# Turning the normalised rows by DMA transposes of 16-bit halves in an attention and feed-forward layer

**Profile.** The page is one execution under the profiler, slowest core; times in us unless marked ns, Lnnn a source line. Parts: engine busy times, 40 slices in busy tenths (PEclk is TensorE's granted clock), DMA queues, the critical chain, the costliest instruction groups (busy, mean ns, idle before and its releaser), DMA issues.

```text
span 1778.9 us, 45434 instructions
## 1 busy us (share of the span) xinstructions
PE 1760.4 (99%) x18909; PEld 1583.8 (89%) x18909; DVE 1521.7 (86%) x3483; ACT 829.3 (47%) x1493; POOL 364.1 (20%) x303
## 2 busy tenths in 40 slices
PE   9999999999999999999999999998999999999999
PEld 7888989989999899989999899977889898989888
DVE  7898989989899899989898889998777778787875
ACT  4444444444444544444444544444454545445453
POOL 1000111101110111101110111102434343434443
PEclk9999999999999999999999999999999999999999
DMA  6122113211221112311121112211221211111110
GB/s 237 49 61 60 38 37 80 54 37 38 43 66 38 37 39 58 98 38 37 43 67 37 38 38 55 55 49 47 73 72 48 72 52 68 60 60 60 60 60 36
DMA packets 107700, 102.02 MB, mean 57 GB/s; under 512 B 65748, under 2 KB 67560, under 8 KB 107496
## 3 DMA queue, kind: packets, MB, share of 16 engines
q1 hardware_dynamic: 107480, 99.11, 19.6%
q10 hardware_dynamic: 16, 0.00, 0.0%
HBM read 48.77 MB, written 34.60 MB: 47 GB/s over the span
## 4 chain that ended last, share of the span: by engine, by line
PE 94%; DVE 5%; issue 1%; ACT 0%; DVEq 0%; ACTq 0%
PE bank L1341 64%; PE lvl L1341 9%; PE bank L1448 3%; PE bank L1349 3%; PE bank L1455 3%; PE bank L1447 3%; PE lvl L1416 3%; PE bank L1439 1%; PE lvl L1399 1%; PE lvl L1434 1%; PE lvl L1428 1%; PE bank L1674 0%; PE bank L1667 0%; DVE xk L1000 0%; DVE K L931 0%
## 5 line engine op out<-in xcount | busy, mean ns | idle before, releaser
L133 POOL TENSOR_TENSOR ln_rs<-ln_ve,mhalf 128x2 f32<-128x2 f32 x64 | 82.8, 1293 | 865.5 <-DVE ln_ve L128 865.5
L1341 PE MATMUL bank<-hT_hi,wq_hi 128*128 128x256 f32 x512 | 148.2, 289 | 1.4 <-DVE hT_lo L759 1.2
L407 POOL COPY og_halves<-og 128x1024 uint16<-128x1024 uint16 x60 | 65.6, 1093 | 407.5 <-DVE og L956 407.5
L1341 PE MATMUL bank<-hT_hi,wk_hi 128*128 128x256 f32 x512 | 148.2, 289 | 0.0
L1341 PE MATMUL bank<-xk_hi,fk_hi 128*128 128x256 f32 x512 | 145.1, 283 | 0.6 <-DVE xk_lo L1013 0.6
L1341 PE MATMUL bank<-hT_hi,wq_lo 128*128 128x256 f32 x512 | 144.9, 283 | 0.0
L1341 PE MATMUL bank<-hT_lo,wk_hi 128*128 128x256 f32 x512 | 144.9, 283 | 0.0
L1341 PE MATMUL bank<-xk_hi,fk_lo 128*128 128x256 f32 x512 | 144.9, 283 | 0.0
L1341 PE MATMUL bank<-xk_lo,fk_hi 128*128 128x256 f32 x512 | 144.9, 283 | 0.0
L1341 PE MATMUL bank<-hT_lo,wq_hi 128*128 128x256 f32 x512 | 144.8, 283 | 0.0
L1341 PE MATMUL bank<-hT_hi,wk_lo 128*128 128x256 f32 x512 | 144.7, 283 | 0.0
(11 more groups left out here) (234 smaller groups left out, 5754.0 us busy)
## 6 DMA issues: line engine op xcount, KB each, us to landing
xs<-in_L_attn_x SPq DMA_DIRECT2D x32, 512.0 KB, 3.9
x_scratch<-xs SPq DMA_DIRECT2D x32, 512.0 KB, 3.4
xs<-x_scratch SPq DMA_DIRECT2D x32, 512.0 KB, 3.6
out<-xs SPq DMA_DIRECT2D x31, 512.0 KB, 2.8
mod_raw<-in_L_wmod SPq DMA_DIRECT2D x6, 1024.0 KB, 7.3
raw_q<-in_L_attn_wq SPq DMA_DIRECT2D x2, 512.0 KB, 4.9
raw_k<-in_L_attn_wk SPq DMA_DIRECT2D x1, 1024.0 KB, 5.8
raw_v<-in_L_attn_wv SPq DMA_DIRECT2D x1, 1024.0 KB, 6.7
```

What stands on the lines that cost most here:

```text
L133: pool.tensor_tensor(out=ln["rs"][:, :], in0=ln["ve"][:, :], in1=mhalf[:, :], op=ALU.pow).then_inc(ln["rstd"], 1)
L407: pool.tensor_copy(halves[:, ch, :].rearrange("p (two e) -> p two e", two=2), og[n % 2][:, ch, :].bitcast(U16).rearrange("p (e two) -> p t ...
L1341: last = pe.matmul(dst, lhs(a, s), rhs(b, s), start=(t == 0), stop=(t == len(terms) - 1))
```

**Starting point.**

- time, median of 3: 1782.2 us (1780.37 to 1782.49)
- the profiled execution: 1780.5 us, span 1778.9 us
- TensorE products busy: 1760.4 us, 99% of the span
- TensorE weight loads: 1583.8 us, 89%
- VectorE (DVE): 1521.7 us, 86%
- ScalarE (ACT): 829.3 us, 47%
- GpSimd (POOL): 364.1 us, 20%
- chain of waits that ended last: TensorE 94%, VectorE 5%
- granted TensorE clock: 0.999 of full speed

**Task.**

```python
def _layernorm(x, axis=-1, eps=1e-05):
    m = jnp.mean(x, axis=axis, keepdims=True)
    v = jnp.var(x, axis=axis, keepdims=True)
    return (x - m) / jnp.sqrt(v + eps)
...
    mod = (_silu(L0_c) @ L0_wmod).reshape(L0_c.shape[0], 6, 1, -1)
    sa, ca, ga, sb, cb, gb = (mod[:, 0], mod[:, 1], mod[:, 2], mod[:, 3], mod[:, 4], mod[:, 5])
    ga = (2 * (ga >= 0) - 1) * jnp.maximum(jnp.abs(ga), 0.25)
    gb = (2 * (gb >= 0) - 1) * jnp.maximum(jnp.abs(gb), 0.25)
    h = _layernorm(x, axis=-1) * (1 + ca) + sa
    x = x + ga * _L0_attn_ref(h, L0_attn_wq, L0_attn_wk, L0_attn_wv, L0_attn_wo, L0_attn_wg1, L0_attn_wg2, L0_attn_norm_w)
    h = _layernorm(x, axis=-1) * (1 + cb) + sb
    x = x + gb * _L0_ffn_ref(h, L0_ffn_W_r, L0_ffn_W_k, L0_ffn_W_v, L0_ffn_mu_r, L0_ffn_mu_k)
    return x
```

```python
        q = jax.nn.silu(x @ wq)
        k = jax.nn.sigmoid(x @ wk)
        v = x @ wv
        f = 1.0 - k
...
        out = _gla_scan(qr, kr, v4, g)
        out = out.reshape(Bx, Tx, E)
        gate = jax.nn.sigmoid(x @ wg1 @ wg2)
        out = out * gate
        mu = jnp.mean(out, axis=-1, keepdims=True)
        var = jnp.mean(jnp.square(out - mu), axis=-1, keepdims=True)
        out = (out - mu) * jax.lax.rsqrt(var + EPS) * norm_w
        return out @ wo
```

```python
            x_prev = jnp.concatenate([jnp.zeros((B, 1, C), x.dtype), x[:, :-1, :]], axis=1)
            xr = mu_r * x + (1.0 - mu_r) * x_prev
            xk = mu_k * x + (1.0 - mu_k) * x_prev
            r = jax.nn.sigmoid(jnp.einsum('btc,dc->btd', xr, W_r))
            k = jnp.einsum('btc,dc->btd', xk, W_k)
            k_act = jnp.square(jax.nn.relu(k))
            out = r * jnp.einsum('btc,dc->btd', k_act, W_v)
```

**Modification.** For attention blocks 8 to 31 and feed-forward blocks 3 to 31 TensorE no longer turns the normalised rows. GpSimd copies each chunk of `xn` into two planes of 16-bit halves, a DMA transpose on the SyncE queue turns the planes, and ScalarE copies them together into float32 words again, then scales and shifts from SBUF. VectorE takes the statistics and the normalising of these blocks earlier in its order, and ScalarE, from feed-forward block 3, makes the input of block m + 1 ahead of its work on block m. The comparison of f with 0.5 gets another scratch tile. The load of W_r is issued later (`LAST - 1` instead of `BPB + 2`), as its place is used by the new tiles.

```diff
--- before.py
+++ after.py
@@ -143,6 +143,22 @@
 
 def fresh(n):
     return n % BPB == 0
+
+
+FIRST_TURN = 8
+
+
+def by_dma(n):
+
+    return FIRST_TURN <= n < NB or n >= NB + 3
+
+
+def dma_before(n):
+    return sum(by_dma(j) for j in range(n))
+
+
+def pe_before(n):
+    return n - dma_before(n)
 
 
 def closing(n):
@@ -241,6 +257,8 @@
         halves = at("og_halves", [P, NC, 2 * E], 186, U16)
         halvesT = at("og_halves_turned", [P, NC, 2 * KT, P], 182, U16)
         raw_o2 = at("raw_o2", [P, KT, E], 190)
+        xn_halves = at("xn_halves", [P, NC, 2 * E], 198, U16)
+        xn_halvesT = at("xn_halves_turned", [P, NC, 2 * KT, P], 202, U16)
 
         raw = {name: at(f"raw_f{name}", [P, KT, E], kb) for name, kb in (("k", 190), ("r", 198), ("v", 190))}
         F = {name: [at(f"f{name}_{part}", [P, KT, E], kb + 8 * i, F32R) for i, part in enumerate(("hi", "lo"))]
@@ -254,10 +272,15 @@
         r = at("r", [P, NC, E], 150)
         ka = [at(f"ka_{part}", [P, KT, TB], 190 + 4 * i, F32R) for i, part in enumerate(("hi", "lo"))]
         xr = [at(f"xr_{part}", [P, KT, TB], 198 + 4 * i, F32R) for i, part in enumerate(("hi", "lo"))]
+        f_halves = at("f_halves", [P, NC, 2 * E], 174, U16)
+        f_halvesT = at("f_halves_turned", [P, NC, 2 * KT, P], 160, U16)
+        xnT = at("xn_turned", [P, NC, KT, P], 170)
         KK, RR, FV, TT = (bank[4], bank[5]), (bank[2], bank[3]), (lbank[1], lbank[0]), (bank[0], bank[1])
 
         mm = {n: sem(ctx, f"mm_{n}") for n in ("t1", "q", "k", "v", "g1", "gate", "lvl", "kt", "o", "ds", "t2", "wo",
                                                "fk", "fr", "fv")}
+        xn_halved, xn_joined = (sem(ctx, n) for n in ("xn_halved", "xn_joined"))
+        xn_turned = [sem(ctx, f"xn_turned{n}") for n in range(NC)]
         h_full, q_sig, k_f, v_sb, g1_hi, gate_sb, kt_sb, ogt_hi, merged_act, qf_sb = (
             sem(ctx, n) for n in ("h_full", "q_sig", "k_f", "v_sb", "g1_hi", "gate_sb", "kt_sb", "ogt_hi", "merged_act", "qf_sb"))
         h_hi, q_sb, qodd, f_eq, f_sb, level, merged, g1_lo, ogt_lo, s_mid, s_new, og_sb, sto_s, varo, ve_o = (
@@ -336,6 +359,18 @@
                 mod_load(GA)
                 mod_load(GB)
 
+                def turn_rows(n, ch):
+
+                    sp.wait_ge(xn_halved, NC * dma_before(n) + ch + 1)
+                    wait(sp, xn_joined, NC * (dma_before(n) - 1) + ch + 1)
+                    sp.dma_start_transpose(xn_halvesT[:, ch, :, :], xn_halves[:, ch, :]).then_inc(xn_turned[ch], 16)
+
+                def turn_f(n, ch):
+
+                    sp.wait_ge(xn_halved, NC * dma_before(n) + ch + 1)
+                    wait(sp, xn_joined, NC * (dma_before(n) - 1) + ch + 1)
+                    sp.dma_start_transpose(f_halvesT[:, ch, :, :], f_halves[:, ch, :]).then_inc(xn_turned[ch], 16)
+
                 def turn_og(n, ch):
 
                     sp.wait_ge(og_halved, 2 * n + ch + 1)
@@ -351,6 +386,9 @@
                         wait(sp, x_out[n % 2], 16 * (n // 2))
                         sp.wait_ge(ln["stat"], n + 1)
                         ln_load(sp, ln, xf if n + 2 < NB else x2d, n + 2)
+                    if NB + 2 < n + 1 < 2 * NB:
+                        for ch in range(NC):
+                            turn_f(n + 1, ch)
                     if n == 0:
                         sp.wait_ge(wo_centred, 1)
                         sp.dma_start(wod.rearrange("(k p) n -> p k n", p=P), w_raw["o"][:, :, :]).then_inc(wo_saved, 16)
@@ -366,11 +404,15 @@
                         rows_in(raw_o2, wod, wo2_in)
                     if n == BPB + 2:
                         sp.wait_ge(w_lo["o"], 2 * KT)
-                        for name in "kr":
-                            rows_in(raw[name], env["W_" + name], raw_in[name])
+                        rows_in(raw["k"], env["W_k"], raw_in["k"])
                     if n == LAST - 1:
+                        sp.wait_ge(xn_joined, NC * dma_before(NB))
+                        rows_in(raw["r"], env["W_r"], raw_in["r"])
                         sp.wait_ge(fw_lo["k"], KT)
                         sp.dma_start(raw["v"][:, :, :], env["W_v"].rearrange("(k p) n -> p k n", p=P)).then_inc(raw_in["v"], 16)
+                    if n + 2 < NB and by_dma(n + 2):
+                        for ch in range(NC):
+                            turn_rows(n + 2, ch)
                     if n < LAST - 1:
                         turn_og(n, 0)
                     if n > 0:
@@ -407,11 +449,21 @@
                     pool.tensor_copy(halves[:, ch, :].rearrange("p (two e) -> p two e", two=2),
                                      og[n % 2][:, ch, :].bitcast(U16).rearrange("p (e two) -> p two e", two=2)).then_inc(og_halved, 1)
 
+                def xn_split(n, ch):
+
+                    pool.wait_ge(ln["xn_ready"], n + 1)
+                    wait(pool, xn_turned[ch], 16 * dma_before(n))
+                    pool.tensor_copy(xn_halves[:, ch, :].rearrange("p (two e) -> p two e", two=2),
+                                     xn[:, ch, :].bitcast(U16).rearrange("p (e two) -> p two e", two=2)).then_inc(xn_halved, 1)
+
                 def attention_body(n):
                     if n > 0:
                         og_split(n - 1, 1)
                         rstd_o(n - 1)
                     ln_rstd(pool, ln, mhalf, n + 2)
+                    if by_dma(n + 2) and n + 2 < NB:
+                        for ch in range(NC):
+                            xn_split(n + 2, ch)
                     if n < LAST - 1:
                         og_split(n, 0)
 
@@ -425,11 +477,24 @@
                     for ch in range(NC):
                         add3(0, ch)
 
+                def f_split(n, ch):
+
+                    pool.wait_ge(ln["xn_ready"], n + 1)
+                    wait(pool, xn_turned[ch], 16 * dma_before(n))
+                    pool.tensor_copy(f_halves[:, ch, :].rearrange("p (two e) -> p two e", two=2),
+                                     xn[:, ch, :].bitcast(U16).rearrange("p (e two) -> p two e", two=2)).then_inc(xn_halved, 1)
+
                 def ffn_body(m):
                     if m + 2 < NB:
                         ln_rstd(pool, ln, mhalf, NB + m + 2)
+                    if 1 < m < NB - 2:
+                        for ch in range(NC):
+                            f_split(NB + m + 2, ch)
                     for ch in range(NC):
                         gate_b(m, ch)
+                    if m == 1:
+                        for ch in range(NC):
+                            f_split(NB + m + 2, ch)
                     for ch in range(NC):
                         add3(m, ch)
 
@@ -465,19 +530,52 @@
                 def h_affine(n):
 
                     act.wait_ge(h_lo, n) if n > 0 else None
+                    act.wait_ge(f_sb, 2 * n) if n > 1 else None
                     for k in range(KT):
                         if k % 2 == 0:
-                            act.wait_ge(mm["t1"], 2 * n + k // 2 + 1)
+                            act.wait_ge(mm["t1"], 2 * pe_before(n) + k // 2 + 1)
                         src = bank[5 - 5 * (k // 2)][:, (k % 2) * TB:(k % 2 + 1) * TB]
                         act.activation(hF[:, k, :], src, ACT.Identity, scale=scl[0][:, n // BPB, k:k + 1],
+                                       bias=sft[0][:, n // BPB, k:k + 1]).then_inc(h_full, 1)
+
+                def h_join(n, ch):
+
+                    act.wait_ge(xn_turned[ch], 16 * (dma_before(n) + 1))
+                    act.wait_ge(h_lo, n)
+                    act.wait_ge(f_sb, 2 * n)
+                    act.copy(hF[:, :, :].bitcast(U16).rearrange("p k (c t two) -> p c two k t", c=NC, two=2)[:, ch],
+                             xn_halvesT[:, ch, :, :].rearrange("p (two k) t -> p two k t", two=2)).then_inc(xn_joined, 1)
+
+                def h_scaled(n):
+                    act.wait_ge(xn_joined, NC * (dma_before(n) + 1))
+                    for k in range(KT):
+                        act.activation(hF[:, k, :], hF[:, k, :], ACT.Identity, scale=scl[0][:, n // BPB, k:k + 1],
                                        bias=sft[0][:, n // BPB, k:k + 1]).then_inc(h_full, 1)
 
                 def h2_affine(m, banks):
                     act.wait_ge(halo, m + 1)
                     for k in range(KT):
                         if k % 2 == 0:
-                            act.wait_ge(mm["t1"], 2 * (NB + m) + k // 2 + 1)
+                            act.wait_ge(mm["t1"], 2 * pe_before(NB + m) + k // 2 + 1)
                         last = act.activation(h2[:, k, 1:TB + 1], banks[k // 2][:, (k % 2) * TB:(k % 2 + 1) * TB], ACT.Identity,
+                                              scale=scl[1][:, m // BPB, k:k + 1], bias=sft[1][:, m // BPB, k:k + 1])
+                    last.then_inc(h_sb, 1)
+
+                def f_join(m, ch):
+
+                    n = NB + m
+                    act.wait_ge(xn_turned[ch], 16 * (dma_before(n) + 1))
+                    act.wait_ge(h_sb, m)
```

(68 more changed lines are left out.)

**Estimate beforehand.** The prediction took TensorE to bound both stages: 1782.2 us, less 45.6 for products removed from 53 blocks, plus 3 for late blocks and the crossing, gave about 1739 us, range 1733 to 1752.

**Effect.** About level: a run takes 0.28% less time than it did.

The changed kernel takes 1776.5 us (median of 7 runs, 1772.74 to 1777.51) against 1780.42 us for the kernel before, a ratio of 0.9972 with a 95% interval of 0.996 to 0.9983. It is faster by about 4 us, where 43 were forecast.

A forecast was written before the change was run, and what follows sets the result against it.

The forecast's parts named there:

- TensorE bounds both stages, and each block without the eight products gives back 0.86 us: 24 attention and 29 feed-forward blocks: TensorE is busy without a gap, so 53 x 0.86, 45.6 us, all shortens the time.
- VectorE does the same work in another order: Attention and feed-forward: VectorE's work is only reordered; added work falls on ScalarE (2.7 us per block) and GpSimd (2.2 us).
- VectorE's idle time of 1.37 us before the level update takes in the statistics and the normalising: Attention: statistics and normalising move ahead of the level update, where VectorE stood idle 1.37 us; rows ready near 618.
- the tight place: Attention: turned halves joined on ScalarE near 625.4, just before it takes the turned keys at 625.60; almost no slack.
- the strongest way to a slower end: Attention: turned halves 4 us late stall TensorE in 24 blocks, 96 less 45.6, giving 1832 us; chance of slower 0.04.
- In feed-forward, VectorE's idle time takes in the early shift and normalising: Feed-forward: VectorE's 3.72 us idle before the low part of the activations has room for the early shift and normalising.
- 3 us allowed for late blocks and the crossing: 3 us added for blocks where VectorE or the joining comes late, and the weight load held back at the crossing.

**Why the forecast of 1739 us was wrong.**

**The main cause.** In attention, GpSimd's new copy that splits the normalised rows into halves and VectorE's instructions with two inputs in SBUF hold each other up. Two of VectorE's, the sign step on f (`f_signed`) and the odd-column product (`q_odd`), grow from 0.69 to 1.41 us each, TensorE's scores near the diagonal (`near_scores`) wait for the second, and TensorE stands idle about 1 us in every block turned by DMA, 27.0 us in all, more than the 21 us that the removed products gave back there. With the split cut to an eighth of its columns (which leaves most of the turned values old ones) and all else kept, the kernel took 1746.3 us instead of 1776.5; with the split added alone to a kernel whose TensorE still turned the attention rows, it went from 1764.0 to 1786.1 us.

**TensorE bounds both stages, and each block without the eight products gives back 0.86 us: right as a price, wrong as a gain in attention.** The feed-forward block went from 17.53 to 16.66 us. The attention block went from 36.51 to 35.64 us only when the split was cut to an eighth of its columns; in the real change it rose to 36.77. TensorE was busy without a gap before, but a round through VectorE ran close beside it: odd-column product, scores near the diagonal, output product, gated output and state on VectorE, levels of the next block, odd-column product again. The turning products come after the output product that starts VectorE's half of this round, so taking them out shortened the round only by the 0.4 us that VectorE had waited for the scaled rows. With the hold-up the round takes 36.77 us and sets the period; without its 1.44 us it would be 35.33 us, less than TensorE's 35.64.

**"VectorE does the same work in another order": the step that failed.** It executed the same 3483 instructions but was busy 54 us longer, 1575.8 against 1521.7 us. The forecast priced the split at 1.09 us of GpSimd, from the copies of the gated output, and added nothing on the other side. In attention the first split of a block takes 2.45 us and the second 1.50, and VectorE loses 1.44 us beside them (twice 1.41 for twice 0.69). And the trace of the kernel before already had the warning: beside one of those copies a product of 128 x 128 on VectorE took 1.23 us, where its twin just ahead took 0.38. From its timeline, VectorE and GpSimd:
```profile
600.73 0.38 DVE L865 TENSOR_TENSOR Tot<-Tot 128x128 f32<-128x128 f32 x1
601.03 1.23 DVE L866 TENSOR_TENSOR Tot<-Tot 128x128 f32<-128x128 f32 x1
...
600.87 1.15 POOL L407 COPY og_halves<-og 128x1024 uint16<-128x1024 uint16 x1 [6.40 <-DVE og L956]
```
The order of events in the changed kernel shows how it works. The first split begins at 917.57 but ends only at 920.02, 2.45 us later, because two products of VectorE with two inputs each run until 918.79. A split of 1.04 us (what the same copy takes in the feed-forward stage) begun then would end at 919.83, and a sign step of 0.69 us begun after it at 920.52; the sign step, recorded from 919.16, ends at 920.57. So whoever comes second waits until the other's instruction has ended. The Trainium skill, page "SBUF — State Buffer", sections "SBUF: two separate sides" and "Who interferes with whom", states that a VectorE instruction with two SBUF inputs contends with a GpSimd instruction that reads SBUF, and that the first to start holds the shared pair of ports until it ends. The trace agrees: 0.69 us became 1.41, 1.04 became 2.45, and the one-input comparison at 918.71 kept its 0.42 us.

**VectorE's idle time of 1.37 us before the level update takes in the statistics and the normalising: nearly right.** The 1.37 us came from a block in which VectorE also scales a part of W_o; regular blocks have 1.95 us. With this order alone added to the feed-forward half of the change, the kernel went from 1760.8 to 1764.0 us. One wait of 1.3 us for `q_odd` appeared, in a block with extra work for VectorE. In regular blocks the order only used up slack: between the end of `q_odd` and the start of the scores near the diagonal lay 1.53 us before and 0.92 us with the new order, of which 0.25 us pass even when TensorE waits. So of the 1.44 us by which the split makes VectorE late about 0.7 could be hidden; under the old order it would have been about 1.3 us (an estimate from the same rows). The split under the old order was not tried, so how much the order adds to the loss is not shown.

**ScalarE's joining copies as the tight place, and as the strongest way to a slower end: they fit.** Joined near 625.4, just before ScalarE takes up the keys at 625.60, was the estimate; measured in a later block, the joins ended at 926.09 and the keys still waited 0.47 us for TensorE. The risk was looked for on the wrong engine.

**In feed-forward, VectorE's idle time takes in the early shift and normalising: right.** With only the feed-forward half in, the kernel took 1760.8 us. GpSimd and VectorE hold each other up there too: four shift products that took 1.67 us take 2.70, and the halo copy of 128x4 elements 1.22 instead of 0.17. It is not the split that runs beside these two but GpSimd's products of r with its gate (line 436, 1.3 us each); the split meets only the low part of the activations (1.79 us for 1.29). VectorE still idles 1.44 and 0.58 us in each block, so nothing reaches TensorE.

The timeline of VectorE, then GpSimd, in a feed-forward block of the changed kernel:
```profile
1601.17 0.69 DVE L1139 TENSOR_TENSOR r<-lvl,r 128x512 f32<-128x512 f32 x1 [0.58 <-PE lvl L1464]
...
1608.73 1.79 DVE L1133 TENSOR_TENSOR ka_lo<-rl,ka_hi 128x512 fp32r<-128x512 f32 x2 [1.44 <-ACT ka_hi L685]
1610.45 2.70 DVE L1108 SCALAR_TENSOR_TENSOR xr<-dd,vec,h 128x256 f32<-128x256 f32 x4
1613.18 1.22 DVE L1116 COPY h<-h 128x4 f32<-128x4 f32 x1
...
1607.36 2.02 POOL L484 COPY f_halves<-xn 128x1024 uint16<-128x1024 uint16 x2 [2.13 <-DVE xn L139]
1610.35 1.32 POOL L436 TENSOR_TENSOR r<-r,gab 128x512 f32<-128x512 f32 x1 [0.97 <-ACT r L690]
1613.07 1.30 POOL L436 TENSOR_TENSOR r<-r,gab 128x512 f32<-128x512 f32 x1 [1.39 <-ACT r L690]
```

**3 us allowed for late blocks and the crossing: too little.** The first feed-forward block that comes by DMA pays the whole chain once, from the normalising through split, transfer, joins and shift to the low part of its input: TensorE waited 4.3 us with the feed-forward half alone and 5.6 us with the whole change. It waited 6.0 us there with the split cut to an eighth, which is most of the 7 us by which that kernel, at 1746.3, missed 1739. The granted clock fell there too. TensorE stood idle from 1276.87 to 1282.51 us, and between 1280 and 1286 the granted clock is half of full speed, the lower of its two levels, where the kernel before has 1.00; products of 256 columns take 0.41 us there and 0.28 once it is back. Stretches of the changed kernel, with PE's busy time first and PEclk ahead of the last two columns:
```profile
1280.00:1286.00 6.00, 3.49 (x16) 3.49 (x17) 5.95 (x10) 5.37 (x7) 1.73 (x2) 0.50 0.00 0
1287.00:1293.00 6.00, 6.00 (x42) 5.51 (x41) 4.48 (x8) 3.49 (x6) 3.66 (x3) 1.00 0.47 175
```

The sum as measured: the feed-forward half gives 19.5 us. 29 blocks of 0.87 are 25.2, less 4.3 at the crossing; about 1.4 are not shown by a row, though the granted clock is at half speed behind that wait here too.

The attention half takes 15.7 us of this back. The two traces hold 10.4 of them (spans of 1771.0 and 1760.6 us): 24 regular blocks would be 6.2 us longer at 0.26 each, blocks where VectorE has extra work are longer still (37.4 us where it scales W_o, one of 39.2), the wait at the crossing is 1.3 us longer, and the last two attention blocks are shorter. The other 5.3 us are what the two profiled executions differ from their medians: 3.8 us below it for the changed kernel (mean granted clock 0.998, 0.995 to 0.997 in its six others), 1.6 us above it for the one with the feed-forward half alone (0.997, 0.998 in its others). 0.003 of 1775 us is 5 us, an estimate of what the clock makes of it; in which stretches the other executions lost clock no trace shows.

**What to carry to other kernels.**

When work moves to GpSimd, lay its interval over VectorE's timeline and count the VectorE instructions with two SBUF inputs that it will meet: each side can lose up to the whole duration of the other, and a price taken from a copy that ran elsewhere does not hold. Read the slack from the trace: the time between the end of the delayed instruction and the start of the one that needs it. Before taking work off a full engine, look for the second longest round of waits and see whether the removed work lies on it; here 0.86 us off TensorE was worth nothing in attention until the round through VectorE was shorter too. A small experiment settles it: cut the suspect's size to an eighth and leave everything else.

**What the runs showed of the hardware.**

- The same copy of 128 x 1024 16-bit elements on GpSimd took 1.04 us in the feed-forward stage, 1.09 us for the gated output, and beside VectorE's two-input products 2.45 us for the first and 1.50 us for the second of a block.
- Cut to an eighth of its elements it still took 1.71 us as the first of a block and 0.79 as the second, but VectorE's two products beside it went back from 1.41 to 0.69 us.
- A VectorE copy of 128x4 elements took 1.22 us instead of 0.17 when it began 0.11 us after a GpSimd product of 1.30 us.
- Behind an idle time of TensorE of 5.64 us its granted clock was 0.50 of full speed for some microseconds, and products of 256 columns took 0.41 instead of 0.28 us.
- The changed kernel has 166 DMA transposes from SBUF to SBUF (60 of the gated output, 58 in feed-forward, 48 in attention); those of the normalised rows landed in 3.1 to 3.2 us at the median, as the 60 of the kernel before did.
